# The last prototype stage of a two-layer transformer kernel, worked token tile by token tile, with dummy products ahead of it

## The chip, the cores and the metric

The kernel runs on all 8 cores of one Trainium2 chip. The batch of 16 sequences is split, two sequences to a core, and the cores do not talk to each other. The metric is device time in microseconds of the slowest core; lower is better. PE is the matrix engine (TensorE), DVE the vector engine, ACT the scalar engine, POOL is GpSimd, SP the engine that here only starts transfers. The clock of PE is granted by the chip: in the profile 1.00 is 2.4 GHz and 0.50 is 1.2 GHz.

## The reference, cut to what matters

Six layers follow each other on x (16 sequences of 512 tokens, 128 wide): a gated mixture of experts, a latent attention, the mixture again, a prototype layer, a local attention, and the same prototype layer again. The change is in the last of them, for the second of a core's two sequences.

```python
def _L1_ffn_ref(x, prototypes, B, A, bias, temp):        # 32 prototypes, rank 16
    d2 = x2 + p2[None, :] - 2.0 * (xf @ prototypes.T)
    w = jax.nn.softmax(-jnp.sqrt(jnp.maximum(d2, 0.0)) / t, axis=1)
    topw, topi = jax.lax.top_k(w, 2)
    topw = topw / jnp.sum(topw, axis=1, keepdims=True)
    for tslot in range(2):
        h = jnp.einsum('nri,ni->nr', B[idx], xf)
        y = jnp.einsum('nor,nr->no', A[idx], h) + bias[idx]
        out = out + wt * y
...
x = x + 0.5 * _L1_ffn_ref(_layernorm(x, axis=-1), ...)
```

## The kernel before, in words

A core keeps its two sequences in SBUF as `x_res`, eight token tiles of 128 tokens (four to a sequence, `NT = 4`). The prototype layer is the class `Proto`. It is run four times on a core, as uses 0 to 3: uses 0 and 1 are the first prototype layer for the two sequences, uses 2 and 3 the last one. `LAST` is 3. Uses 0 to 2 are woven into the attention layers as side work: each is a list of 64 ticks, and each engine's program takes ticks as it goes through its own slots. Use 3 comes when all else is done, so it stands alone at the end of the program, and each engine simply walks through ticks 0 to 63. The tick numbers therefore set only the order of instructions on each engine; semaphores do the rest.

What use 3 does, by engine and by the lines of the profile:

- norm of the four tiles (DVE L119 to L168, POOL L157), their transposition (PE L177), copy to `proto_xnT` (ACT L182);
- distances (PE L646, L649, ACT L580), the two nearest prototypes and their weights `proto_w` (DVE L469 to L544, POOL L604 and L607, ACT L585);
- beside that, PE multiplies each tile by all 512 columns of B (`down`, L617), into four banks of their own for use 3;
- PE transposes `proto_w` (L654), ACT copies it to `proto_wT` (L588);
- DVE multiplies a tile's 512 products by its weights (`weigh`, L484) into one of two buffers `proto_hw`; PE transposes them in four pieces (`turn`, L630), ACT copies the result to `proto_hwT` (L592);
- PE makes the bias product of all four tiles at once, 512 columns (L669), and adds to it, in the same bank, four products per tile with A (`up`, L636);
- DVE adds the bank of all four tiles to `x_res` (`add`, L490), and SP stores the sequence, 256 KB, in one transfer (L2228).

A product of 128x128 float32 shows in the profile as two matmul rows, a transposition as one, and one of 512 columns as two long rows. `keep_warm` (L50) makes products of the identity with itself whose result nobody reads; the mixture layer has them at a few places. Every use shares the tuple of ticks that stands in `Proto`; in it the order of use 3 on PE is: three `turn`, bias, `up` 0, `turn` 3, `up` 1 to 3.

Of the kernel before, what the change touches and what calls it, by code (L numbers as in the profile page):

```python
# [14 lines left out]
ALU = mybir.AluOpType  # L15
# [3 lines left out]
P = 128  # L19
# [396 lines left out]
        return tick  # L416


class Proto:


# [6 lines left out]
    def __init__(self, nc, sb, m):  # L428
        self.nc, self.m = nc, m
        self.norm = Norm(nc, sb, m, "proto")  # L430
        t = lambda name: sb("proto_" + name, [P, NT, NPROTO])
        self.x2 = sb("proto_x2", [P, NT])
        self.d2, self.eq, self.rest, self.key = t("d2"), t("eq"), t("rest"), t("key")
        self.first, self.second, self.w = t("first"), t("second"), t("w")
        self.dist = sb("proto_dist", [P, 2, NT])
        self.small = sb("proto_small", [P, 10, NT])
        self.wT = sb("proto_wT", [P, P])
        self.hw = sb("proto_hw", [P, 2, NPROTO, RANK])
        self.hwT = sb("proto_hwT", [P, NR // P, L])
        self.squares_out = self.hwT[:, 0, :].rearrange("p (k d) -> p k d", d=D)  # L440
        self.xnT = sb("proto_xnT", [P, L])
        s = lambda name, per=1: Signal(nc, "proto_" + name, per)
        self.cross, self.sq, self.pair_done, self.dist_done = s("cross_products"), s("xn_squares"), s("two_smallest"), s("distances")
        self.gap, self.e_done, self.w_done = s("distance_gap"), s("second_exp"), s("weights")
        self.wt_ps, self.wt_sb = s("weightsT"), s("weightsT_copied")
        self.h, self.hw_done, self.ht, self.ht_sb = s("down", NT), s("down_weighted", NT), s("downT", NT), s("downT_copied", NT)
        self.o, self.done = s("up"), s("x_added")
        self.near = s("distances_squared")
        self.top = Chain(nc, "proto_nearest_steps", 14)

    def down_bank(self, use, k):
        return self.m.main[k] if use == self.LAST else self.m.side[0]

    def norm_bank(self, use):
        return self.m.main[0] if use == self.LAST else self.m.side[0]

    def turn_bank(self, use, k):
        return self.m.main[NT + k % 2] if use == self.LAST else self.m.side[1]

    def vector(self, dve):  # L460
# [31 lines left out]
        def tick(use, b, t):  # L492
            if t == 0:
                if use and use != self.LAST:

                    dve.wait_ge(self.done.sem, self.done.at(use - 1))
                dve.wait_ge(*m.x_for_proto[use])
                norm.vector_partials(use, b, (NT - 1,) if use == self.LAST else (0, 1))
            elif t == 1:
                if use != self.LAST:  # L500
                    norm.vector_partials(use, b, (2, 3))
            elif t == 2:
                norm.vector_sums(dve, use)
            elif t == 3:
                norm.vector_mean(dve, use)
            elif t == 4:
                norm.vector_var(dve, use)
            elif t in (9, 10):
                norm.vector_apply(dve, use, b, ((0, 1), (2, 3))[t - 9])
                if t == 10 and use == self.LAST:  # L510

                    add(use - 1, b - 1)
            elif 20 <= t < 25:
                if t == 20:
                    dve.wait_ge(self.near.sem, self.near.at(use))
                    top.begin(use)
                smallest(d2[:, :, :], first[:, :, :], 0, top, t - 20)
            elif t == 25:
                dve.wait_ge(top.sem, top.step())
                nc.vector.scalar_tensor_tensor(self.rest[:, :, :], first[:, :, :], BIG, d2[:, :, :], ALU.mult, ALU.add).then_inc(top.sem, 1)  # L520
            elif 26 <= t < 31:
                if t == 26:
                    dve.wait_ge(top.sem, top.step())
                smallest(self.rest[:, :, :], second[:, :, :], 2, self.pair_done, t - 26)
            elif t == 34:
                dve.wait_ge(self.dist_done.sem, self.dist_done.at(use))
                nc.vector.tensor_tensor(small[:, 4, :], self.dist[:, 1, :], self.dist[:, 0, :], ALU.subtract).then_inc(self.gap.sem, 1)
            elif t == 37:

                dve.wait_ge(self.pair_done.sem, self.pair_done.at(use))  # L530
                dve.wait_ge(self.e_done.sem, self.e_done.at(use))
                nc.vector.tensor_scalar(small[:, 6, :], small[:, 5, :], 2.0, 2.0, ALU.mult, ALU.add).then_inc(top.sem, 1)
            elif t == 38:
                nc.vector.tensor_tensor(second[:, :, :], second[:, :, :], bc(small[:, 5, :], 2, NPROTO), ALU.mult).then_inc(top.sem, 1)
            elif t == 39:
                dve.wait_ge(top.sem, top.step())
                nc.vector.reciprocal(small[:, 7, :], small[:, 6, :]).then_inc(top.sem, 1)
            elif t == 40:
                dve.wait_ge(top.sem, top.step())
                nc.vector.tensor_tensor(first[:, :, :], first[:, :, :], second[:, :, :], ALU.add).then_inc(top.sem, 1)  # L540
                top.step()
            elif t == 41:
                dve.wait_ge(top.sem, top.step())
                nc.vector.tensor_tensor(self.w[:, :, :], first[:, :, :], bc(small[:, 7, :], 2, NPROTO), ALU.mult).then_inc(self.w_done.sem, 1)  # L544
            elif t in self.WEIGH_AT:
                if t == self.WEIGH_AT[0]:
                    dve.wait_ge(self.w_done.sem, self.w_done.at(use))
                weigh(use, self.WEIGH_AT.index(t))
            elif t == 63 and use != self.LAST - 1:
                add(use, b)  # L550
        return tick

    def scalar(self, act):
# [9 lines left out]
        def tick(use, b, t):  # L563
# [19 lines left out]
            elif t == 35:  # L583
                act.wait_ge(self.gap.sem, self.gap.at(use))
                nc.scalar.activation(self.small[:, 5, :], self.small[:, 4, :], ACT.Exp, scale=m.neg_inv_t[:, 0:1]).then_inc(self.e_done.sem, 1)  # L585
            elif t == 44:
                act.wait_ge(self.wt_ps.sem, self.wt_ps.at(use))
                nc.scalar.copy(self.wT[:, :], m.side[1][:, 0:P]).then_inc(self.wt_sb.sem, 1)  # L588
            elif t in self.BACK_AT:
                k = self.BACK_AT.index(t)  # L590
                act.wait_ge(self.ht.sem, self.ht.at(use, k + 1))
                nc.scalar.copy(self.hwT[:, :, k * P:(k + 1) * P],  # L592
                               self.turn_bank(use, k).rearrange("p (c t) -> p c t", t=P)).then_inc(self.ht_sb.sem, 1)
# [16 lines left out]
    def tensor(self, pe):  # L610
# [9 lines left out]
        def turn(use, k):  # L620
            pe.wait_ge(self.hw_done.sem, self.hw_done.at(use, k + 1))
            free = k - 1 if use == self.LAST else k
            if free > 0:

                pe.wait_ge(self.ht_sb.sem, self.ht_sb.at(use, free))
            elif k == 0:
                pe.wait_ge(self.wt_sb.sem, self.wt_sb.at(use))
            flat = self.hw[:, k % 2].rearrange("p n r -> p (n r)")
            for q in range(NR // P):
                last = nc.tensor.transpose(self.turn_bank(use, k)[:, q * P:(q + 1) * P], flat[:, q * P:(q + 1) * P], m.ident[:, :])  # L630
            last.then_inc(self.ht.sem, 1)

        def up(use, k):
            pe.wait_ge(self.ht_sb.sem, self.ht_sb.at(use, k + 1))
# [6 lines left out]
        def tick(use, b, t):  # L641
            if t == 12:
                norm.tensor(pe, use, self.norm_bank(use))
            elif t == 16:
# [5 lines left out]
                                            m.protoT[:, :], start=False, stop=(k == NT - 1), skip_group_check=True)  # L650
                last.then_inc(self.cross.sem, 1)
            elif t == 43:
                pe.wait_ge(self.w_done.sem, self.w_done.at(use))
                nc.tensor.transpose(m.side[1][:, 0:P], self.w[:, :, :].rearrange("p k n -> p (k n)"),  # L654
                                    m.ident[:, :]).then_inc(self.wt_ps.sem, 1)
            for k in range(NT):
                if t == self.TURN_AT[k]:
                    turn(use, k)
                if t == (self.DOWN_AT[0] if use == self.LAST else self.DOWN_AT[k]):
                    down(use, k)  # L660
            if t == self.UP_AT[0]:

                pe.wait_ge(self.hw_done.sem, self.hw_done.at(use))
                if use == self.LAST:

                    pe.wait_ge(self.done.sem, self.done.at(use - 1))
                if use == 0:
                    pe.wait_ge(m.proto_b_loaded, 16 * NT)
                nc.tensor.matmul(m.side[0], self.wT[:, :], m.proto_b[:, :, :].rearrange("p k o -> p (k o)"),  # L669
                                 start=True, stop=False, skip_group_check=True)  # L670
            for k in range(NT):
                if t == self.UP_AT[k]:
                    up(use, k)
        return tick


# [1410 lines left out]
def program(nc, x_in, Wq0, Wkv_down, Wk_up, Wv_up, Wout0, gate_w, gate_b, expert_w, expert_b,  # L2087
# [4 lines left out]
    with ctx:  # L2092
# [128 lines left out]
        with ExitStack() as stack:  # L2221
            local.allocate(allocator(stack))
            with nc.Block() as block:
                @block.sync
                def _(sp):
                    for b in range(NB):
                        sp.wait_ge(proto.done.sem, proto.done.at(2 + b))
                        sp.dma_start(out[b].rearrange("(k p) d -> p k d", p=P), m.x[:, b * NT:(b + 1) * NT, :]).then_inc(stored, 16)  # L2228
                    sp.wait_ge(stored, 16 * NB)

                @block.gpsimd
                def _(pool):
# [50 lines left out]
```

## Time and profile before

| | |
|---|---|
| median of three timed runs | 459.29 us (456.89 to 459.81) |
| profiled execution, its own time | 457.71 us |
| its slowest core, first to last instruction | 456.2 us (core 1) |
| spans of the eight cores | 450.6 to 456.2 us |
| PE busy on core 1 | 382.6 us (84%) |
| DVE, ACT, POOL busy | 223.4, 248.5, 161.9 us |
| mean granted clock, by core | 0.913 to 0.931 |

The time of an execution lies 1.5 us above the span of its slowest core. Where nothing else is said, rows are of core 1 of the profiled execution, with times from the start of its span. The cores reach the same instruction up to 6 us apart, since each has its own pattern of full and half clock.

### The profile page before, as it was taken

How to read it: one execution, taken by the hardware profiler on the slowest of the kernel's cores; microseconds unless marked ns; L12 is line 12 of the kernel's file. 1: busy time of each engine (PE TensorE's matmuls, PEld its weight loads, DVE VectorE, ACT ScalarE, POOL GpSimd, SP SyncE). 2: the span in 40 equal slices, each digit the busy share in tenths (PEclk: the TensorE clock that was granted, in tenths of full speed). 3: DMA queues.
4: the chain of work that ended last, by engine and by line, in shares of the span. 5: the costliest groups of instructions: out<-in, count | busy, mean ns of one | idle time of the engine just before them, and what ended most of it. 6: DMA issues, size and time to landing. Idle time of an engine off the chain costs nothing. (4 is left out here: it accounts for less than half of the span.)

```text
span 456.2 us, 11359 instructions; the slowest of 8 cores (450.6 to 456.2 us)
## 1 busy us (share of the span) xinstructions
PE 382.6 (84%) x3673; PEld 285.7 (63%) x3673; DVE 223.4 (49%) x643; ACT 248.5 (54%) x892; POOL 161.9 (35%) x228
## 2 busy tenths in 40 slices
PE   4997569988987998799787749888879999989956
PEld 4884345656865676665565537546568877876835
DVE  2114546665566358356775184564543244454351
ACT  1225257887767688558681122665526575774222
POOL 5204104867544466526762010252112211241010
PEclk9999556999999999699999959995989999999987
DMA  5640003122155263021000000000000000000000
GB/s 169 133 155 7 0 15 78 32 65 53 43 134 145 60 200 97 19 68 26 3 1 1 1 1 2 0 3 2 1 2 1 2 3 1 3 3 2 1 24 23
DMA packets 20520, 18.01 MB, mean 39 GB/s; under 512 B 7536, under 2 KB 15536, under 8 KB 20208
## 3 DMA queue, kind: packets, MB, share of 16 engines
q1 hardware_dynamic: 17584, 13.10, 11.0%
q10 hardware_dynamic: 2880, 4.19, 3.0%
q8 instruction: 31, 0.51, 0.5%
q14 instruction: 25, 0.20, 0.1%
HBM read 7.32 MB, written 2.62 MB: 22 GB/s over the span
## 5 line engine op out<-in xcount | busy, mean ns | idle before, releaser
L1443 POOL TENSOR_TENSOR latent_p<-latent_p,latent_rinv 128x512 f32<-128x512 f32 (+1 forms) x96 | 83.6, 899 | 80.2 <-DVE latent_rinv L1311 80.2
L1386 ACT ACTIVATE latent_p<-bank,latent_nmax 128x128 f32<-128x128 f32 (+3 forms) x128 | 67.6, 541 | 18.7 <-DVE latent_nmax L1306 18.2
L1306 DVE TENSOR_REDUCE latent_nmax<-bank 128x1 f32<-128x384 f32 (+3 forms) x88 | 54.5, 636 | 24.8 <-PE bank L1520 24.5
L1518 PE MATMUL bank<-latent_stack,q_stack 128*128 128x128 f32 (+3 forms) x128 | 53.0, 465 | 15.8 <-ACT latent_p L1386 10.0
L1530 PE MATMUL bank<-ident,latent_p 128*128 128x128 f32 x320 | 44.7, 282 | 4.8 <-POOL latent_p L1443 3.0
L1762 POOL TENSOR_TENSOR local_p<-local_p,local_rinv 128x256 f32<-128x256 f32 x32 | 19.8, 620 | 77.4 <-DVE local_rinv L1810 77.4
L1910 ACT ACTIVATE local_p<-bank,local_nmax 128x65 f32<-128x65 f32 x128 | 38.7, 326 | 11.6 <-DVE local_nmax L1805 11.6
L1394 ACT COPY latent_pT<-bank 128x512 f32<-128x512 f32 x56 | 32.5, 595 | 21.0 <-PE bank L1530 20.6
L1518 PEld LDWEIGHTS bank<-latent_stack,q_stack 128*128 128x128 f32 x128 | 27.3, 215 | 25.7 <-issue 25.4
L1530 PEld LDWEIGHTS bank<-ident,latent_p 128*128 128x128 f32 x320 | 36.2, 146 | 7.8 <-issue 7.4
L371 PE MATMUL bank<-expert_w,moe_xnT 128*128 128x512 f32 x64 | 34.3, 629 | 3.0 <-DVE x_res L236 1.5
L236 DVE SCALAR_TENSOR_TENSOR x_res<-bank,moe_w,x_res 128x128 f32<-128x128 f32 x64 | 22.3, 349 | 17.8 <-PE bank L371 13.6
L1520 PE MATMUL bank<-causal,identb 128*128 128x128 bf16 x128 | 30.4, 244 | 0.0
L2058 PE MATMUL bank<-M,local_zT 128*128 128x128 f32 x256 | 30.2, 276 | 0.0
L2058 PEld LDWEIGHTS bank<-M,local_zT 128*128 128x128 f32 x256 | 29.6, 194 | 0.0
L1910 ACT ACTIVATION_READ_ACCUMULATOR local_p<-bank,local_nmax 128x1 f32 x128 | 27.7, 217 | 0.0
L1386 ACT ACTIVATION_READ_ACCUMULATOR latent_p<-bank,latent_nmax 128x1 f32 x128 | 27.5, 215 | 0.0
L1746 ACT COPY local_zT<-bank 128x512 f32<-128x512 f32 x32 | 17.4, 604 | 18.1 <-PE bank L2041 17.8
L313 ACT ACTIVATE moe_part<-bank,moe_w 128x128 f32<-128x128 f32 x64 | 19.0, 377 | 13.6 <-PE bank L371 13.6
L1545 PE MATMUL bank<-latent_pT,lat 128*32 128x128 f32 x640 | 24.5, 281 | 1.6 <-issue 0.6
L2041 PE MATMUL bank<-local_pT,xwin 64*128 64x512 f32 (+1 forms) x64 | 20.4, 554 | 4.0 <-DVE local_pT L1735 4.0
L50 PE MATMUL bank<-ident 128*128 128x128 f32 x118 | 20.2, 327 | 3.6 <-POOL ident L783 2.8
(233 smaller groups left out, 753.1 us busy)
## 6 DMA issues: line engine op xcount, KB each, us to landing
q_stack<-q_high SPq DMA_DIRECT2D x56, 64.0 KB, 2.0
q_stack<-q_low SPq DMA_DIRECT2D x56, 64.0 KB, 2.0
Wqk<-in_L_attn_w_qkv SPq DMA_DIRECT2D x2, 512.0 KB
products_per_g<-fold_buf ACTq DMA_DIRECT2D x1, 1024.0 KB, 6.1
rows_per_h<-products_per_g ACTq DMA_DIRECT2D x1, 1024.0 KB, 6.0
products_per_h<-fold_buf ACTq DMA_DIRECT2D x1, 1024.0 KB, 4.2
x_res<-in_L_attn_x_bld SPq DMA_DIRECT2D x2, 256.0 KB, 3.3
expert_w<-in_L_ffn_expert_w SPq DMA_DIRECT2D x1, 512.0 KB, 8.6
```

The costliest lines, as they stand in the source:

```text
L236: nc.vector.scalar_tensor_tensor(xk, m.side[0][:, e * D:(e + 1) * D], w[:, k, e:e + 1], xk, ALU.mult, ALU.add).then_inc(mix.sem, 1)
L371: nc.tensor.matmul(m.side[half], self.xnT[:, k * P:(k + 1) * P], m.expert_w[:, half * L:(half + 1) * L], start=True, stop=True).then_inc(s ...
L1306: nc.vector.tensor_reduce(self.nmax[:, u % 2, j0:j1], self.scored(u, beat), AX.X, ALU.max, negate=True).then_inc(self.mx.sem, 1)
L1386: nc.scalar.activation(self.p[:, u % self.PBUFS, j, 0:n], self.scored(u, beat)[:, j - j0, :], ACT.Exp, bias=self.nmax[:, u % 2, j:j + 1], ...
L1394: nc.scalar.copy(self.pT[:, u % 2, k, :], self.bank(job)).then_inc(self.back[False].sem, 1)
L1443: last = nc.gpsimd.tensor_tensor(pu, pu, bc(self.rinv[:, u % 4, j:j + 2], 2, end - start), ALU.mult)
L1518: nc.tensor.matmul(bank[:, j - j0, :], self.qS[:, (b * NG + g) % 2, j, qb * P:(qb + 1) * P], self.latS[:, b, 0:(qb + 1) * P], start=True, ...
L1520: last = nc.tensor.matmul(bank[:, j - j0, qb * P:(qb + 1) * P], m.identb[:, :], m.causal[:, :], start=False, stop=True, skip_group_check=True)
L1530: last = nc.tensor.transpose(bank[:, j * P:(j + 1) * P], self.p[:, u % self.PBUFS, j, k * P:(k + 1) * P], m.ident[:, :])
L1545: last = nc.tensor.matmul(bank[j * LD:(j + 1) * LD, 0:P], self.lat[:, b, k, :], self.pT[:, u % 2, k, j * P:(j + 1) * P], start=(k == 0), s ...
L1910: last = nc.scalar.activation(self.p[:, v % self.PBUFS, g, u % 2 * KW:(u % 2 + 1) * KW], self.scored(u)[:, g, :], ACT.Exp, bias=self.nmax[ ...
L2058: last = nc.tensor.matmul(bank[:, 0:D], self.zT[:, h, k * P:(k + 1) * P], m.M1[:, h, :], start=False, stop=(h == H - 1))
```

## The change

For use 3 alone there is an order of its own, `ProtoLast`. Each tile has its own bias product of 128 columns (`last_up`, in four parts), written to the tile's own bank (the one its `down` product has just left), its four products with A, its own addition to `x_res`, and the output is stored in two transfers of two tiles (128 KB) each. `turn` of tile 0 no longer waits for the copied weights; the first bias product does. Ahead of the transposition of the weights, and behind the wait for the addition of use 2, stand 14 dummy products of 128x128. Uses 0 to 2 keep their order.

```diff
+class ProtoLast:
+    WEIGH_AT, DOWN_AT, TURN_AT, BACK_AT, UP_AT = (44, 45, 46, 47), (36, 36, 36, 36), (45, 46, 48, 50), (45, 46, 47, 48), (47, 49, 51, 52)
+    WARM = 14
...
+    def last_up_bank(self, k):
+        return self.m.main[k][:, 0:D]
...
-            elif t == 63 and use != self.LAST - 1:
+            elif t == 63 and use < self.LAST - 1:
                 add(use, b)
+            elif t == 63 and use == self.LAST:
+                for k in range(NT):
+                    dve.wait_ge(self.last_o.sem, k + 1)
+                    xk = m.x[:, b * NT + k, :]
+                    nc.vector.tensor_tensor(xk, xk, self.last_up_bank(k), ALU.add).then_inc(self.last_done.sem, 1)
...
-            elif k == 0:
+            elif k == 0 and use != self.LAST:
                 pe.wait_ge(self.wt_sb.sem, self.wt_sb.at(use))
...
+        def last_up(k):
+            if k == 0:
+                pe.wait_ge(self.wt_sb.sem, self.wt_sb.at(self.LAST))
+            pe.wait_ge(self.hw_done.sem, self.hw_done.at(self.LAST, k + 1))
+            nc.tensor.matmul(self.last_up_bank(k), self.wT[:, :], m.proto_b[:, k, :], start=True, stop=False, skip_group_check=True)
+            pe.wait_ge(self.ht_sb.sem, self.ht_sb.at(self.LAST, k + 1))
+            for q in range(NR // P):
+                last = nc.tensor.matmul(self.last_up_bank(k), self.hwT[:, q, k * P:(k + 1) * P], m.AT[:, q, :],
+                                        start=False, stop=(q == NR // P - 1), skip_group_check=True)
+            last.then_inc(self.last_o.sem, 1)
...
             elif t == 43:
+                if use == self.LAST:
+
+                    pe.wait_ge(self.done.sem, self.done.at(use - 1))
+                    keep_warm(nc, m, m.side[0], ProtoLast.WARM)
                 pe.wait_ge(self.w_done.sem, self.w_done.at(use))
...
-                if use == self.LAST:
-
-                    pe.wait_ge(self.done.sem, self.done.at(use - 1))
...
+                    for k in (0, 2):
+                        sp.wait_ge(proto.last_done.sem, k + 2)
+                        sp.dma_start(rows[1][:, k:k + 2, :], m.x[:, NT + k:NT + k + 2, :]).then_inc(stored, 16)
+                    sp.wait_ge(stored, 16 * 3)
```

How this stands on PE at the end of the program, first before: L654 transposes the weights, L630 is `turn`, L669 the bias product, L636 `up`.

```order
L617 MATMUL bank<-BT,proto_xnT 128x512 x4
L654 MATMUL bank<-ident,proto_w 128x128
L630 MATMUL bank<-ident,proto_hw 128x128 x12
L669 MATMUL bank<-proto_b,proto_wT 128x512
L636 MATMUL bank<-AT,proto_hwT 128x128 x4
L630 MATMUL bank<-ident,proto_hw 128x128 x4
L636 MATMUL bank<-AT,proto_hwT 128x128 x12
```

And now on PE, where the lines are numbered anew: L687 transposes the weights, L648 is `turn`, L655 a tile's bias product, L658 its `up`.

```order
L635 MATMUL bank<-BT,proto_xnT 128x512 x4
L50 MATMUL bank<-ident 128x128 x14
L687 MATMUL bank<-ident,proto_w 128x128
L648 MATMUL bank<-ident,proto_hw 128x128 x8
L655 MATMUL bank<-proto_b,proto_wT 128x128
L658 MATMUL bank<-AT,proto_hwT 128x128 x4
L648 MATMUL bank<-ident,proto_hw 128x128 x4
L655 MATMUL bank<-proto_b,proto_wT 128x128
L658 MATMUL bank<-AT,proto_hwT 128x128 x4
L648 MATMUL bank<-ident,proto_hw 128x128 x4
L655 MATMUL bank<-proto_b,proto_wT 128x128
L658 MATMUL bank<-AT,proto_hwT 128x128 x4
```

The third `turn` and the fourth moved between the `up` groups of the tiles, and a last L655 with its L658 ends the program as before an `up` did. On DVE at the same place, first before (L484 weighs, L490 adds):

```order
L544 TENSOR_TENSOR proto_w<-proto_first,proto_small 128x128 [waits proto_nearest_steps]
L484 TENSOR_TENSOR proto_hw<-bank,proto_w 128x512 [waits proto_weights,proto_down]
L484 TENSOR_TENSOR proto_hw<-bank,proto_w 128x512 [waits proto_down]
L484 TENSOR_TENSOR proto_hw<-bank,proto_w 128x512 [waits proto_down,proto_downT] x2
L490 TENSOR_TENSOR x_res<-x_res,bank 128x512 [waits proto_up]
```

and now (L497 weighs, L568 adds):

```order
L557 TENSOR_TENSOR proto_w<-proto_first,proto_small 128x128 [waits proto_nearest_steps]
L497 TENSOR_TENSOR proto_hw<-bank,proto_w 128x512 [waits proto_weights,proto_down]
L497 TENSOR_TENSOR proto_hw<-bank,proto_w 128x512 [waits proto_down]
L497 TENSOR_TENSOR proto_hw<-bank,proto_w 128x512 [waits proto_down,proto_downT] x2
L568 TENSOR_TENSOR x_res<-x_res,bank 128x128 [waits proto_last_up] x4
```

The order on DVE is the same; the one addition of 512 columns is four of 128, each with its own wait.

## Rows read from the trace of the kernel before

**Rows 1.** Spans and mean granted clock of the cores.
```profile
core 1: 456.2 us, clock 0.921
...
core 3: 454.1 us, clock 0.916
```
**Rows 2.** Chain that ended last, its end on core 1: start us, us, what.
```profile
442.12 0.30 DVE proto_w L544
...
442.56 0.46 PE bank L654
...
443.38 0.16 issue
443.54 1.94 PE bank L630 x8
...
445.67 1.09 PE bank L630 x4
446.76 1.81 PE bank L669 x2
...
449.56 0.44 PE bank L630 x4
450.00 2.69 PE bank L636 x24
...
452.79 0.69 DVE x_res L490
```
**Rows 3.** Stretches of core 1: length, busy of PE, PEld, DVE, ACT, POOL, granted clock, DMA.
```profile
440.00:442.00 2.00, 0.00 (x0) 0.00 (x0) 1.37 (x7) 0.30 (x1) 0.18 (x1) 0.96 0.00 0
448.00:449.00 1.00, 1.00 (x6) 0.63 (x5) 0.00 (x0) 0.00 (x0) 0.00 (x0) 0.67 0.00 0
```
**Rows 4.** PE in order of time: start, us, line, tiles, count, idle before.
```profile
427.78 1.02 PE L669 MATMUL bank<-proto_b,proto_wT 128*128 128x512 f32 x2
435.18 3.68 PE L617 MATMUL bank<-BT,proto_xnT 128*128 128x512 f32 x8
```
**Rows 5.** The same place on core 5, in the chain that ended last there.
```profile
440.75 0.70 DVE proto_hw L484
...
441.70 1.84 PE bank L630 x8
```
**Rows 6.** Two stretches of core 5, columns as in rows 3.
```profile
441.00:442.00 1.00, 0.33 (x3) 0.33 (x3) 1.00 (x2) 0.27 (x1) 0.00 (x0) 0.91 0.00 0
...
445.00:446.00 1.00, 1.00 (x4) 0.41 (x4) 0.00 (x0) 0.51 (x1) 0.00 (x0) 0.88 0.00 0
```
**Rows 7.** PE on dummy products elsewhere on core 1, in order of time.
```profile
2.80 4.18 PE L50 MATMUL bank<-ident 128*128 128x128 f32 x18 [2.80 <-POOL ident L783]
43.98 0.91 PE L50 MATMUL bank<-ident 128*128 128x128 f32 x6 [0.82 <-ACT AT L831]
```
**Rows 8.** ACT and DVE in order of time on core 1, the same columns.
```profile
428.03 0.59 ACT L592 COPY proto_hwT<-bank 128x512 f32<-128x512 f32 x1 [4.22 <-PE bank L630]
427.61 0.29 DVE L1829 TENSOR_TENSOR x_res<-x_res,bank 128x128 f32<-128x128 f32 x1 [3.13 <-PE bank L2058]
432.92 0.69 DVE L490 TENSOR_TENSOR x_res<-x_res,bank 128x512 f32<-128x512 f32 x1 [1.15 <-PE bank L636]
```
**Rows 9.** The store's issue, and transfers: KB each, median us from issue to landing.
```profile
453.56 0.39 SPq L2228 DMA_DIRECT2D out<-x_res  x1
out<-x_res SPq DMA_DIRECT2D x2, 256.0 KB, 2.3
q_stack<-q_high SPq DMA_DIRECT2D x56, 64.0 KB, 2.0
```
**Rows 10.** Core 1, columns as in rows 3: behind six dummies, and latent attention.
```profile
45.80:46.00 0.20, 0.00 (x0) 0.00 (x0) 0.10 (x2) 0.00 (x0) 0.00 (x0) 0.72 0.00 0
226.80:230.20 3.40, 1.88 (x13) 1.50 (x13) 3.10 (x11) 2.31 (x8) 1.95 (x2) 1.00 0.00 0
230.20:233.60 3.40, 2.72 (x25) 1.78 (x23) 3.02 (x5) 3.40 (x16) 3.18 (x4) 1.00 0.02 5
```

More of the change, by code:

```diff
@@ L447, in __init__ @@
         self.o, self.done = s("up"), s("x_added")
+        self.last_o, self.last_done = s("last_up", NT), s("last_x_added", NT)
         self.near = s("distances_squared")
@@ L452, in down_bank, with on @@
         return self.m.main[k] if use == self.LAST else self.m.side[0]
+    def on(self, use):
+        return ProtoLast if use == self.LAST else self
     def norm_bank(self, use):
         return self.m.main[0] if use == self.LAST else self.m.side[0]
+    def last_up_bank(self, k):
+        return self.m.main[k][:, 0:D]
     def turn_bank(self, use, k):
@@ L544, in tick @@
                 nc.vector.tensor_tensor(self.w[:, :, :], first[:, :, :], bc(small[:, 7, :], 2, NPROTO), ALU.mult).then_inc(self.w_done.sem, 1)
-            elif t in self.WEIGH_AT:
-                if t == self.WEIGH_AT[0]:
+            elif t in self.on(use).WEIGH_AT:
+                if t == self.on(use).WEIGH_AT[0]:
                     dve.wait_ge(self.w_done.sem, self.w_done.at(use))
-                weigh(use, self.WEIGH_AT.index(t))
-            elif t == 63 and use != self.LAST - 1:
+                weigh(use, self.on(use).WEIGH_AT.index(t))
+            elif t == 63 and use < self.LAST - 1:
                 add(use, b)
+            elif t == 63 and use == self.LAST:
[3 more added lines that the diff above has]
+                    nc.vector.tensor_tensor(xk, xk, self.last_up_bank(k), ALU.add).then_inc(self.last_done.sem, 1)
         return tick
@@ L588, in tick @@
                 nc.scalar.copy(self.wT[:, :], m.side[1][:, 0:P]).then_inc(self.wt_sb.sem, 1)
-            elif t in self.BACK_AT:
-                k = self.BACK_AT.index(t)
+            elif t in self.on(use).BACK_AT:
+                k = self.on(use).BACK_AT.index(t)
                 act.wait_ge(self.ht.sem, self.ht.at(use, k + 1))
@@ L656, in tick @@
             for k in range(NT):
-                if t == self.TURN_AT[k]:
+                if t == self.on(use).TURN_AT[k]:
                     turn(use, k)
-                if t == (self.DOWN_AT[0] if use == self.LAST else self.DOWN_AT[k]):
+                if t == (self.on(use).DOWN_AT[0] if use == self.LAST else self.on(use).DOWN_AT[k]):
                     down(use, k)
-            if t == self.UP_AT[0]:
+            if t == self.on(use).UP_AT[0] and use != self.LAST:
                 pe.wait_ge(self.hw_done.sem, self.hw_done.at(use))
-                if use == self.LAST:
-                    pe.wait_ge(self.done.sem, self.done.at(use - 1))
                 if use == 0:
@@ L671, in tick @@
             for k in range(NT):
-                if t == self.UP_AT[k]:
-                    up(use, k)
+                if t == self.on(use).UP_AT[k]:
+                    last_up(k) if use == self.LAST else up(use, k)
         return tick
@@ L2225, in _ @@
                 def _(sp):
[L2226 to L2229, printed above, removed]
+                    rows = [out[b].rearrange("(k p) d -> p k d", p=P) for b in range(NB)]
+                    sp.wait_ge(proto.done.sem, proto.done.at(2))
+                    sp.dma_start(rows[0], m.x[:, 0:NT, :]).then_inc(stored, 16)
+                    for k in (0, 2):
+                        sp.wait_ge(proto.last_done.sem, k + 2)
+                        sp.dma_start(rows[1][:, k:k + 2, :], m.x[:, NT + k:NT + k + 2, :]).then_inc(stored, 16)
+                    sp.wait_ge(stored, 16 * 3)
                 @block.gpsimd
```

## The prediction, as it was put on record

> **What bounds the kernel now.** I read the cores' spans first, then the chain that ended last, then the granted clock along its end, and only then single instructions. The spans say whose time counts: core 1 [rows 1]. Its execution took 457.71 us, 1.51 us more than that span, and all sums below are made against 457.71.
>
> Since the changed stage is the last of the program and nothing runs beside it, each of its waits stands bare in the time. The end of the chain [rows 2] shows what it is made of. Up to 442.42 it is DVE's short steps to the weights; the change touches none of them. From there it is PE nearly without a break, to 452.74, then one DVE addition and the store.
>
> Now the clock: it is 0.96 in the mean of 440 to 442 and 0.67 in that of 448 to 449 [rows 3]. With two levels this means that it fell at about 441.84 and rose at about 448.66. PE had been without work since 438.86, the end of its `down` products [rows 4]. So the last stage begins at 1.2 GHz, and 6.8 us pass at it. That is seen in the chain too: the bias product takes 1.81 us there (0.90 for each of its two rows), while the same two rows stand at 1.02 in use 2, and the eight `down` rows make 3.68, so about 0.45 each [rows 2, 4].
>
> **The new chain, with full clock.** From rows at full clock: four transpositions 0.44 us, eight `up` rows 0.89 to 0.90 (24 take 2.69) [rows 2], so one tile's bias product, two such rows, 0.22.
>
> - Weights' transposition: starts at 442.56 as before.
> - `turn` 0: needs tile 0 weighed. On core 5, where the clock was still full, the weighing took 0.70 and PE began 0.25 after its end, and that was 0.97 behind the transposition of the weights, as on core 1 [rows 2, 5]. So the wait for `proto_wT` which the change takes from it gives nothing: start 443.53, end 443.97.
> - `turn` 1: DVE weighs tiles 0 and 1 back to back, the second ends about 443.88, and with the 0.25 PE may start at 444.13 and ends at 444.57.
> - Bias 0: 444.57 to 444.79. ACT has copied `turn` 0 (begun 0.09 after its last result as in use 2, 0.59 long [rows 8]) at about 444.81; with 0.16 from ACT to PE [rows 2], `up` 0 runs from 444.97 to 445.87.
> - Then PE has its input always in time: `turn` 2 0.44, bias and `up` 1 1.12, `turn` 3 0.44, bias and `up` 2 1.12, bias and `up` 3 1.12. The sum is 4.24: 450.11. I checked the tightest waits: tile 2 is weighed by 445.0 and needed at 445.87; the copy of `turn` 2 ends near 447.2 and is needed at 448.1; that of `turn` 3 ends near 448.7, needed at 449.2.
> - The last addition is of 128 columns, 0.29 against 0.69 [rows 8, 2], with 0.15 before it for the product's end and the semaphore: it ends at about 450.55. Before, it ended at 453.48. **That is 2.9 us.**
>
> In parts: the pieces of 1.94, 1.09 and 1.81 that ran at half clock become 1.04 (with the wait for tile 1), 0.44 and 0.88 [rows 2], which is 2.5 us; the smaller addition brings the 0.4; the short waits that go and those that come cancel. Cutting the bias in four changes no column count; it costs nothing but is what lets a tile end by itself.
>
> **The store.** The first half leaves while PE works on tiles 2 and 3, and is hidden by 4.5 us of PE work (bare, it would cost the 0.39 that one issue takes [rows 9]). The last transfer is 128 KB instead of 256. Transfers of 64 KB take 2.0 us to landing and this one 2.3 [rows 9], so halving it is worth 0.1 to 0.3; if its issue of 0.39 halves too, 0.2 more. I take 0.3, in bounds of 0 and 0.5.
>
> **The dummies.** They start when the `down` products end, at 438.7; the wait ahead of them, for the addition of use 2, has been met since 433.61 [rows 8]. Queued behind them is the weights' transposition, wanted at 442.56, and for it waits ACT. 14 products are 28 rows. Six such rows at full clock took 0.91 us, thus 0.13 each with the start taken off, or 0.112 by the `up` rows [rows 7, 2]: 3.1 to 3.6 us, an end between 441.8 and 442.3. Hidden, with 0.2 to 0.7 to spare. The three additions of the first tiles on DVE stand behind the last weighing, each waits for its own tile and nothing but the next addition stands behind it; cover is PE's work again.
>
> Sum: 2.9 + 0.3 = **3.2 us**, 457.71 to 454.5. The three timed runs and the profiled one are 456.89, 457.71, 459.29 and 459.81, with 458.5 in the middle, so the profiled one lies 0.8 below the middle and 1.6 below the stated median. I forecast 458.5 - 3.2 = **455.3 us**.
>
> **Rivals.**
>
> A, *the clock falls behind the dummies*. Between the end of the dummies and `up` 0, some 3 us, PE has only nine transpositions and a bias product, in three separate pieces. The profile has both answers. Behind six dummy products that ended at 44.9 the clock was falling 1.0 us later (0.72 in 45.8 to 46.0), while in 226.8 to 230.2 PE was busy for 1.88 of 3.40 us and the clock stayed, 1.00 in what follows too [rows 7, 10]. For the price I take the shorter of the half-clock times that the cores show at this place, that of core 5 from 441.8 to 445.2 [rows 6]: 3.4 us at half clock in a part where PE is the bound, so 1.7 us come back, and the gain is 1.5 us (457.0 in the middle). The Trainium skill, TensorE: Matmul & The Clock Gate, Part 4 (PE-mode transpose), says that transposing products do not count as PE work for the clock gate. By that rule the pieces after the dummies are nearly idle time for the clock, and this rival would be the forecast. The rows here speak half for it: the transpositions of 443.54 to 446.76 passed without lifting the clock, which rose 1.9 us later, behind the bias product [rows 2, 3].
>
> B, *the dummies do not hold the clock at all*, or run at half themselves: it falls at 441.84 as now. Then `turn` 0 starts at 443.53, two turns and the bias take 2.15, `up` 0 follows at once with 1.72 to 447.4, `turn` 2 ends at 448.27, and the rest, 3.8 us at full clock after a bit at half, ends at 452.2. The addition ends at 452.6: gain 0.9, with the store 1.2 (457.3). Against it: PE is now busy exactly where it was idle when the clock fell.
>
> C, *the dummies overrun, and it gets slower*. At the start of the program 18 such rows took 4.18 us, 0.23 each [rows 7]. 28 of them at that price are 6.5 us, from 438.7 to 445.2, and everything behind starts 2.6 us late. If the clock stays half until near 448.7 as now, PE ends at about 454.3 in place of B's 452.2, and with addition and store the time is 1.0 us above before (459.5); if it came back only after the end, up to 2.7 more. It decides where the overrun is above B's gain of 1.2, that is from 0.18 per row. Against it: the clock is full where they start, and the row of six says 0.13.
>
> D, *the gain does not show in the slowest core*. On cores 3 and 5 the clock fell later relative to this stage, after the weights (core 5 had it full until `turn` had begun [rows 5, 6]), so they have less to win, about 2.1 us. Core 3 stands 2.1 below core 1 [rows 1]; it would come to 451.8 where core 1 comes to 453.0, so core 1 still decides. In another execution a core of that kind may be last: gain 2.1 to 2.3 (456.2).
>
> **How the numbers follow.** Full clock and core 1's kind last (the forecast): 0.5. A: 0.22. D: 0.16. B: 0.08. C: 0.04. The range: below, the best case is 3.7 (all bounds of the store, no waits) from an execution 1.6 below the middle: 453.2, and some noise: 452.9. Above, A and B with the middle give 457.0 and 457.3; I stop at 457.5, which leaves out C and the slow half of A and B in a high execution. A measurement of this kernel can tell about 1% from no change, which is 4.6 us. The forecast is 0.7%, near the mark: with medians that themselves move by 0.3 to 0.5%, I let 0.23 of the forecast's 0.5 and 0.05 of D's 0.16 come out beyond 1%; A and B almost none. On the slow side stand most of C and a stray median. So faster 0.28, same 0.69, slower 0.03.
>
> **What would show it.** In the profile after: 28 rows of L50 of about 0.11 to 0.13 us ending before the weights' transposition; clock 1.00 from 438 to the end of PE (A: 0.50 for 3.4 us from some point behind 444; B: 0.50 before 443); the first `turn` 0.97 behind the weights' transposition; about 7.6 us from that transposition to PE's end (10.1 before); a last addition of 0.29; and 2.2 to 2.5 us from the issue of the last store to the end (2.6 before). The forecast is wrong if the clock shows a half stretch on the slowest core, if the copies on ACT come later than `up` wants them, or if the store keeps its 2.3 us.

## The result and the profile after

| | before | changed |
|---|---|---|
| median, first comparison | 459.08 us (20 executions) | 457.00 us (20) |
| ratio, 95% interval | | 0.9951 (0.9927 to 0.9975) |
| median, on another chip | 458.30 us (30) | 455.65 us (12) |
| ratio, 95% interval | | 0.9944 (0.9916 to 0.9972) |
| mean span over all cores and executions, same chip | 453.6 us | 450.6 us |
| time less the longest span, mean | 1.55 us | 2.26 and 2.41 us |

By the interval of the first comparison the change wins 1.1 to 3.4 us, 2.2 in its middle; on the other chip 2.6. Forecast were a gain of 3.2 and a time of 455.3. The span of a core (from its first to its last instruction) became 3.0 us shorter, and something behind the span gave back 0.7 to 0.9. Executions in which the cores of one die ran longer at a lower clock are left out of ratios and means, not of the medians.

First the slowest core and its clock in the profile after, beside [rows 1].

```profile
core 4: 453.4 us, clock 0.928
```

The end of the chain on that core (start us, us, what), which answers to [rows 2]:

```profile
442.77 0.30 DVE proto_w L557
...
443.23 0.70 DVE proto_hw L497
443.94 0.14 issue
444.07 1.22 PE bank L648 x8
445.30 0.22 PE bank L655 x2
445.52 1.13 PE bank L658 x8
446.65 0.44 PE bank L648 x4
447.09 0.22 PE bank L655 x2
447.31 0.89 PE bank L658 x8
448.20 0.44 PE bank L648 x4
448.64 0.22 PE bank L655 x2
448.87 0.89 PE bank L658 x8
449.76 0.22 PE bank L655 x2
449.98 0.91 PE bank L658 x8
450.94 0.04 issue
450.98 0.29 DVE x_res L568
```

It is the order that was written: two `turn`, then bias and `up` of tile 0, and from there PE without a break. Every piece stands at its full-clock price; where [rows 2] has 1.81 for the bias product of all tiles there are four of 0.22. PE in order of time around the dummies (start, us, line, tiles, count, idle before):

```profile
439.33 3.29 PE L50 MATMUL bank<-ident 128*128 128x128 f32 x28
443.21 0.30 PE L687 MATMUL bank<-ident,proto_w 128*128 128x128 f32 x1 [0.58 <-DVE proto_w L557]
444.07 1.22 PE L648 MATMUL bank<-ident,proto_hw 128*128 128x128 f32 x8 [0.56 <-DVE proto_hw L497]
```

The 28 rows of dummies take 3.29 us, 0.11 each, and PE then waits 0.58 for the weights: they are hidden. And the clock, in stretches of the same core (columns as in [rows 3]), beside the 0.96 and 0.67 that stood there:

```profile
440.00:442.00 2.00, 2.00 (x20) 2.00 (x19) 1.20 (x7) 0.30 (x1) 0.82 (x1) 1.00 0.01 4
443.00:444.00 1.00, 0.30 (x1) 0.14 (x1) 0.83 (x3) 0.27 (x1) 0.00 (x0) 1.00 0.00 0
448.00:449.00 1.00, 1.00 (x11) 1.00 (x11) 0.29 (x1) 0.27 (x1) 0.00 (x0) 1.00 0.00 0
```

In 443 to 444 PE did 0.30 us of work, and the clock stayed at 1.00. It did so on all eight cores. From the start of the weights' transposition to the end of the last addition the stage takes 8.06 or 8.07 us on each of the eight; before it took 10.9 to 11.0 on six and 10.1 on cores 3 and 5. In the mean that is 2.66 us less.

The store: from the end of the last addition (451.27) to the end of the span (453.45) 2.18 us on core 4, 2.18 to 2.21 on all, before 2.67 to 2.69, so 0.49 less. Together with the stage that is 3.15 us in the mean, and the spans show it.

### The profile page after: what moved, and what is told of

The parts are those of the page before. It is cut to its first block and busy times, and to the rows that moved or that the text cites. A ratio compares the mean times of both kernels' runs of the same rounds, so it can differ in the third digit from the quotient of the medians.

```text
span 453.4 us, 11438 instructions; the slowest of 8 cores (447.2 to 453.4 us)
## 1 busy us (share of the span) xinstructions
PE 383.5 (85%) x3707; PEld 287.9 (63%) x3707; DVE 223.8 (49%) x646; ACT 248.2 (55%) x892; POOL 161.9 (36%) x228
## 5 line engine op out<-in xcount | busy, mean ns | idle before, releaser
L50 PE MATMUL bank<-ident 128*128 128x128 f32 x146 | 23.4, 317 | 3.6 <-POOL ident L813 2.8
L50 PEld LDWEIGHTS bank<-ident 128*128 128x128 f32 x146 | 21.6, 226 | 5.4 <-issue 5.2
```

The source lines that it names most:

```text
L50: nc.tensor.matmul(bank[:, 0:P], m.ident[:, :], m.ident[:, :], start=True, stop=True)
```

## The experiments

In the table the stage is the time from the start of the weights' transposition to the end of the last addition, for the eight cores of the profiled execution; the excess is an execution's time less its longest span, in the mean; the mean span is over all cores and executions, and stands as its difference from the kernel before on the same chip (there 453.6 to 454.1). In brackets behind a stage stands the number of cores.

| kernel | stage, us | mean span to before's | excess | ratio to before |
|---|---|---|---|---|
| before | 10.1 (2 cores), 10.9 to 11.0 (6) | 0 | 1.55 | |
| changed, again | 8.06 (8) | -3.0 | 2.41 | 0.9944 (0.9916 to 0.9972) |
| no dummies | 9.30 (4), 10.2 (4) | -0.7 | 1.68 | 0.9999 (0.9970 to 1.0028) |
| dummies only | 9.04 (3), 10.6 (5) | -0.3 | 1.55 | 1.0006 (0.9982 to 1.0029) |
| one store | 8.06 (8) | -3.2 | 2.34 | 0.9937 (0.9911 to 0.9964) |
| 7 dummies | 8.06 (6), 9.31 (2) | -3.0 | 1.79 | 0.9950 (0.9919 to 0.9980) |
| 10 dummies | 8.06 (6), 9.3 (2) | -2.6 | 1.72 | 0.9965 (0.9932 to 0.9997) |
| 28 dummies | 7.28 (8), begun 2.4 late | -1.9 | 1.54 | 0.9956 (0.9928 to 0.9984) |
| 4 wide dummies | 8.06 (8) | -3.0 | 2.34 | 0.9949 (0.9924 to 0.9975) |
| four stores | 8.06 (8) | -3.2 | 2.47 | 0.9942 (0.9915 to 0.9968) |
| changed + 10 early dummies | 8.06 (8) | -4.0 | 1.55 | 0.9909 (0.9864 to 0.9955) |
| the same again | 8.06 (8) | -3.5 | 1.57 | 0.9919 (0.9888 to 0.9951) |
| the same, four stores | 8.06 (8) | -3.7 | 1.75 | 0.9939 (0.9908 to 0.9971) |

A difference of mean spans is uncertain by 0.2 to 0.35 us (standard error). Kernels told of together below ran on one chip.

**The changed kernel again.** No edit.

> The changed kernel once more, unaltered. The profile gives 3.4 us less from the transposition of the weights to the end of the span than before on its slowest core (10.2 against 13.6), the median of the runs shown only 2.1 less. Theory 1: the stage really wins 3.4 on most cores (2.6 where the clock had fallen later), and the rest is the spread of the slowest of eight cores, whose spans differ by 6 to 9 us for reasons that lie ahead of this stage. Then the mean span over all cores and runs falls by 2.8 to 3.4, and the profile shows the clock full to the end on every core. Theory 2: in a part of the executions the clock still falls behind the dummies; then a profile should show a core with half clock behind 441, or the mean span falls by 2 or less.

Theory 1 held: the mean span fell by 3.0 (453.6 to 450.6), and the clock was full through the stage on all cores of this profile too. Of the excess neither theory said anything: it rose from 1.55 to 2.41. That, not a clock that falls, is where the rest of the gain went.

**No dummies.**

```diff
-    WARM = 14
+    WARM = 0
```

> The changed kernel with no dummy products, all else kept. Theory 1 (the dummies hold the clock, and most of the gain is the clock): PE idles 3.7 us, the clock falls as before, the stage from the weights' transposition to the end of the last addition takes about 10.1 us in place of 8.1 (before 10.9), the whole is 1.2 to 1.4 us below before and 2 above the change. Rival (order, small bias parts and the split store bring the gain): within 0.5 us of the change.

The clock fell on all eight cores. Core 0 shows for how long, in stretches:

```profile
444.00:445.00 1.00, 0.48 (x4) 0.51 (x4) 0.97 (x2) 0.27 (x1) 0.00 (x0) 0.88 0.00 0
445.00:448.00 3.00, 3.00 (x16) 2.91 (x16) 1.38 (x2) 1.17 (x2) 0.00 (x0) 0.50 0.00 0
448.00:449.00 1.00, 1.00 (x10) 1.00 (x10) 0.29 (x1) 0.13 (x1) 0.00 (x0) 0.92 0.00 0
```

Half clock for 3.4 us on the four cores whose stage takes 9.30; on the four where it takes 10.2 the clock falls ahead of the weights and stays at half for 6.8 us. The mean stage is 9.74: order, small bias products and small additions alone win 1.0 us of stage. The store in two parts is in this kernel too, and stage and store together come to 1.5; yet the mean span fell by only 0.7, and no run shows where the rest went. The gain in time that was expected, 1.2 to 1.4, did not show: 0.0, with an interval that ends at a gain of 1.4. Theory 1 holds for the mechanism, and its total was probably too high.

**Dummies only.** The kernel before, and ahead of its transposition of the weights:

```diff
+                if use == self.LAST:
+                    pe.wait_ge(self.done.sem, self.done.at(use - 1))
+                    keep_warm(nc, m, m.side[0], 14)
```

> The kernel before with 14 dummy products ahead of the transposition of the weights, and nothing else of the change. Theory 1: the pieces that were at half clock come down by 2.4 us; weights' transposition to the end of the addition 8.5 (10.9 before, 8.1 with the change), total 2.4 below before. Rival (the per-tile order is what keeps PE busy enough for full clock): the clock falls behind the dummies, and the gain is below 1.2.

The clock fell, as the rival has it, on five cores of eight, and in the time there is no gain. PE of core 0, in order of time:

```profile
437.47 0.30 PE L657 MATMUL bank<-ident,proto_w 128*128 128x128 f32 x1 [0.58 <-DVE proto_w L544]
438.44 1.12 PE L630 MATMUL bank<-ident,proto_hw 128*128 128x128 f32 x8 [0.67 <-DVE proto_hw L484]
440.12 0.95 PE L630 MATMUL bank<-ident,proto_hw 128*128 128x128 f32 x4 [0.56 <-DVE proto_hw L484]
440.86 1.92 PE L669 MATMUL bank<-proto_b,proto_wT 128*128 128x512 f32 x2
```

and the clock in two stretches of it:

```profile
440.00:441.00 1.00, 0.88 (x5) 0.91 (x6) 0.46 (x1) 0.24 (x1) 0.00 (x0) 0.64 0.00 0
...
443.00:444.00 1.00, 1.00 (x7) 1.00 (x7) 0.00 (x0) 0.00 (x0) 0.00 (x0) 0.65 0.00 0
```

It fell at 440.3, behind the dummies, and rose at 443.7. Between the two `turn` and the third stands a wait of 0.56 for DVE which in the new order is filled by the bias product and `up` of tile 0. The new order also brings forward the first product that is not a transposition: here it starts at 440.86, 4.0 us behind the end of the dummies (436.89), in the changed kernel 2.7 us behind it (442.62 to 445.30). Which of the two keeps the clock up no run separates. On core 2 the same rows ran without a fall, and the stage took 9.04, where theory 1 had 8.5. So at full clock the new order is still worth 1.0 us, 0.4 of it by the smaller last addition. And the parts of the change do not add up: the order alone wins 1.0 us of stage, the dummies alone 0.7, both 2.66. The dummies hold the clock to the weights, the order holds it from there.

**One store.** The second sequence in one transfer, behind all four additions:

```diff
-                    for k in (0, 2):
-                        sp.wait_ge(proto.last_done.sem, k + 2)
-                        sp.dma_start(rows[1][:, k:k + 2, :], m.x[:, NT + k:NT + k + 2, :]).then_inc(stored, 16)
+                    sp.wait_ge(proto.last_done.sem, NT)
+                    sp.dma_start(rows[1], m.x[:, NT:2 * NT, :]).then_inc(stored, 16)
```

> The changed kernel, but the second sequence stored in one transfer of 256 KB after the last addition. From the end of the last addition to the end of the span: 2.7 us as before if the size of the last transfer sets it (2.1 with the change), so 0.5 to 0.6 above the change. Rival, that the landing is a fixed time: 2.1 still.

From the last addition to the end of the span: 2.67 to 2.75 us on the eight cores, as before. The size of the last transfer sets it: 0.5 us for 128 KB. The mean span does not resolve it (3.2 below before, with two stores 3.0).

**7 and 28 dummies, 4 wide ones, four stores.** `WARM` is 7, or 28; or the dummies are four products of the identity with `m.BT`, 512 columns each; or SP stores each tile as it is added.

```diff
-                    keep_warm(nc, m, m.side[0], ProtoLast.WARM)
+                    for _ in range(4):
+                        nc.tensor.matmul(m.side[0], m.ident[:, :], m.BT[:, :, :].rearrange("p c r -> p (c r)"), start=True, stop=True)
```

> The changed kernel with 7 dummy products in place of 14. They end 1.6 us earlier, so PE is without work for about 2.2 us ahead of the weights' transposition in place of 0.6. Theory 1 (the clock holds as long as PE has some work in every stretch): some cores fall, some hold; stage 8.06 where it holds and 9.3 to 10.2 where it falls. Rival: half of them does as well as all, 8.06 on all eight cores. Theory of the records (an execution's time runs on behind the last instruction because PE's many short instructions are recorded more slowly than they run): time less longest span about 2.1, below the 2.3 of the change.

> The changed kernel with 28 dummy products in place of 14. At 0.113 us a row they take 6.4 us and end 2.6 us after the weights are ready: weights' transposition about 2.6 us late, the rest of the stage unchanged at full clock, mean core span 2.6 above the change and near that of before. Rival: the dummies' end and the next product overlap enough to hide a part, below 2. Theory of the records: time less longest span 2.5 or more; if it were the short tail alone, back to 1.6 to 1.9.

> The changed kernel with the second sequence stored in four transfers of one tile (64 KB), each as its tile is added. Last transfer 64 KB: from the last addition to the end of the span 1.9 in place of 2.2, if the size of the last one sets it as from 256 to 128 KB (0.5 less). Rival: the issue of about 0.4 us is fixed and tiles come 1.1 us apart, but the third is still being written when the last starts: 2.2 still. Total 0.1 to 0.3 below the change, not to be told from it by the time.

> The changed kernel with 4 dummy products of 512 columns in place of 14 of 128: 8 matmul rows of 0.43 in place of 28 of 0.113, nearly the same time on PE (3.5 against 3.3) with 20 weight loads and 20 matmuls fewer. Stage 8.06 and full clock on all cores by either theory. The execution's time lies 2.3 us above the longest span with the change and 1.55 before. Theory of the records: with fewer PE instructions ahead of the end it comes back to 1.6 to 1.9, and the time is 0.4 to 0.7 below the change. Rival, that the excess belongs to the end of the program itself (dense additions and stores): 2.3 still.

With 7 the clock held on six cores. Core 2 is one where it fell, behind a wait of 2.14 us (0.58 with 14):

```profile
440.76 1.72 PE L50 MATMUL bank<-ident 128*128 128x128 f32 x14
444.62 0.30 PE L687 MATMUL bank<-ident,proto_w 128*128 128x128 f32 x1 [2.14 <-DVE proto_w L557]
445.49 1.75 PE L648 MATMUL bank<-ident,proto_hw 128*128 128x128 f32 x8 [0.56 <-DVE proto_hw L497]
```

With 28 the dummies overran the weights: their transposition starts 2.4 us late, but the stage is 0.8 shorter, so its end comes 1.6 late, not 2.6: the rival, below 2, was right. The mean span is 1.9 below before, where the change is 3.0 below:

```profile
441.49 6.41 PE L50 MATMUL bank<-ident 128*128 128x128 f32 x56
447.74 0.27 PE L687 MATMUL bank<-ident,proto_w 128*128 128x128 f32 x1
447.85 1.04 PE L648 MATMUL bank<-ident,proto_hw 128*128 128x128 f32 x8
```

`turn` 0 follows the weights' transposition at once, since DVE had weighed the tiles meanwhile; its wait of 0.56 took up that much of the delay. Four stores end the span 1.89 to 1.92 behind the last addition, 0.3 below two; the time does not show it.

The theory of the records fell. Wide dummies have 20 matmul rows fewer and the same excess, 2.34; 28 dummies have the most and an excess of 1.54. What does go with the excess is a transfer of 16 KB in one piece on a queue that carries instructions; on core 0 the profile before has 31 of them and the one after 32. That it is PE's program is read from what moves it, the number of PE's products. In the first profile after, the span of core 4 ends at 453.4, and the last column (GB/s) shows 16 in the stretch of 1 us behind:

```profile
454.00:455.00 1.00, 0.00 (x0) 0.00 (x0) 0.00 (x0) 0.00 (x0) 0.00 (x0) 1.00 0.00 0
455.00:456.00 1.00, 0.00 (x0) 0.00 (x0) 0.00 (x0) 0.00 (x0) 0.00 (x0) 1.00 0.06 16
```

It starts at 455.18, 1.7 us behind the last instruction, and as far behind theirs on the other seven cores. It is there on most or all cores (six to eight of eight) of the kernels with 2.3 or more. Before, without dummies and with 7 there is no such transfer behind the span (excess 1.55, 1.68, 1.79); with dummies only and with 28 it comes within the stage (1.55, 1.54).

**Ten dummies early, and ten in place of fourteen.** The first lengthens the program ahead of the stage, at the start of the local attention; the second shortens the stage's own.

```diff
 class Local:
-    WARM = (0, 0)
+    WARM = (10, 0)
```

> The changed kernel with 10 further dummy products far ahead of the last stage: at the start of the local attention, where PE waits 6.3 us for DVE's normalised input (at 0.215 us a row and half clock they take 4.3 us of it, at full 2.3). In every profile of a kernel whose time lies 2.3 us above its longest span, most cores fetch 16 KB of PE's program (one transfer, instruction queue) 1.7 us behind the last instruction; where the excess is 1.5 to 1.8 there is none, or it comes earlier, in the stage. Theory of the fetch: a longer program ahead of the stage moves that fetch into it, and the excess falls from 2.3 to 1.5 to 1.6, as with 28 dummies. Rival: the excess belongs to the short last stage at full clock, and stays 2.3. Apart from it the spans: unchanged if these dummies do nothing for the clock, up to 2 us less if they hold it through the ten half-clock microseconds that stand there on every core.

> The changed kernel with 10 dummy products in place of 14: they end about 0.9 us earlier, 1.5 us ahead of the weights' transposition. Clock: held on all or all but one of the cores (7 held it on six of eight), stage 8.06 where held, mean core span within 0.3 of the change. Theory of the fetch: the program is shorter by 8 matmul rows; with 14 fewer rows there was no fetch behind the end and the excess was 1.8, so 1.8 or 2.3 with nothing between, going with whether the profile shows the fetch. Rival (the excess grows with the dummies' number): about 2.0.

With the early dummies the transfer moved into the stage. On core 4, whose weights' transposition starts at 445.34 and whose span ends at 455.6:

```profile
448.00:449.00 1.00, 1.00 (x12) 1.00 (x11) 0.34 (x2) 0.11 (x1) 0.00 (x0) 1.00 0.06 16
...
457.00:458.00 1.00, 0.00 (x0) 0.00 (x0) 0.00 (x0) 0.00 (x0) 0.00 (x0) 0.69 0.00 0
```

Behind the span the last column is 0, and the excess fell to 1.55 (1.50 to 1.59 over all executions), with the stage unchanged at 8.06. The rival, that the excess belongs to the short stage at full clock, is out. The early dummies also did something for the clock. Core 0 after the change, and then with them:

```profile
260.00:261.00 1.00, 0.00 (x0) 0.00 (x0) 0.71 (x6) 0.00 (x0) 0.00 (x0) 0.75 0.00 0
261.00:270.00 9.00, 4.40 (x12) 3.43 (x13) 7.63 (x15) 2.84 (x5) 2.28 (x2) 0.50 0.00 0
270.00:271.00 1.00, 1.00 (x5) 0.80 (x4) 0.46 (x1) 0.00 (x0) 0.00 (x0) 0.63 0.00 0
```

```profile
263.00:264.00 1.00, 0.00 (x0) 0.00 (x0) 1.00 (x1) 1.00 (x1) 0.50 (x1) 0.80 0.00 0
264.00:270.00 6.00, 5.04 (x12) 4.03 (x13) 4.75 (x9) 1.78 (x5) 0.00 (x0) 0.50 0.01 3
270.00:271.00 1.00, 1.00 (x5) 0.83 (x5) 0.55 (x5) 0.49 (x1) 0.00 (x0) 0.78 0.00 0
```

Half clock for 6.8 us in place of 10.2, and so on every core of the three profiles with early dummies. It is the fastest kernel of the study: 0.9909 and, the second time, 0.9919. With 10 dummies in place of 14 the clock fell on two cores of eight, one more than expected; the transfer stood behind the span still, but only 1.0 to 1.6 behind, and the excess was 1.51 to 2.06, in the mean 1.72: neither of the two values expected, nor the rival's 2.0.

**Early dummies, with four stores and alone once more.**

> The changed kernel with the 10 dummy products at the start of the local attention and with the second sequence stored tile by tile. Theory of the fetch: with the fetch inside the stage the 0.3 us that the stores by tile take off the span (and which the time did not show) come out: excess 1.55 on every run, from the last addition to the end of the span 1.9, mean core span 0.3 below the version with two stores. Rival: the many small stores have a cost of their own behind the span (the engine that issues them fetched 8 KB of its program there too), excess 1.8 or more.

> The changed kernel with the 10 dummy products at the start of the local attention once more, unaltered, on the same chip as the version with stores by tile: both theories as before for this kernel, excess 1.55, mean core span 449.5 to 450.2, ratio to before 0.990 to 0.994.

In the span the 0.3 us of the four stores are there (1.89 to 1.92 from the last addition to its end), in the time they are not. The excess is 1.75, and on every core an 8 KB transfer on another instruction queue stands 1.8 to 1.9 us behind the span; it stood there too in the first kernel with four stores and in none with two. So the rival, a cost of the stores behind the span, fits what happened; whether it is the longer program of SP or the stores themselves was not separated. Alone once more, the early dummies gave an excess of 1.57 and 0.9919, within what was expected; their mean span, 450.5, lies just above the 449.5 to 450.2 expected.

## Why the prediction was right, and where it was not

*The time.* Measured were 457.0 where 455.3 was forecast; 0.6 of the difference is that the kernel before had 459.1 and not the 458.5 that was taken, 1.1 that the gain was smaller. 457.0 is also the time that rival A had. The time alone would not tell the forecast from it; the clock in the profile does.

*The clock.* Right: the clock held through the stage on all 72 cores of the nine profiles with at least 14 small or 4 wide dummies and the new order. Rival A was a real one all the same. It happened on five of eight cores with the old order, and on two of eight with 7 and with 10 dummies. What the prediction did not see is that the order itself decides it. It put 2.5 us down to the clock and let the waits cancel; at full clock the old order takes 9.04, so of the 2.85 us that a core such as core 1 gained the clock alone is worth 1.9, and the order and the smaller addition 1.0.

*The rule on transposing products.* The prediction quoted the Trainium skill, TensorE: Matmul & The Clock Gate, Part 4, by which they do not count as PE work in the same way for the clock gate, and rival A would have been the forecast by it. In the changed kernel only transpositions, one bias product and two waits of about 0.6 stand between the dummies and `up` 0, and the clock never fell: what the prediction drew from the rule for the time did not come. The rule itself no run tests. The first product that is not a transposition begins 2.7 us behind the dummies, and that may have been soon enough; with dummies only it begins 4.0 us behind them, and there the clock did fall on five cores of eight, as it might by the rule.

*The stage.* Forecast 8.0 us from the weights' transposition to the end of the last addition, measured 8.06. In it terms were off and nearly cancelled. `turn` 0 begins 0.86 behind the transposition, not 0.97 as [rows 5] had it: its wait for the copied weights did cost 0.11, also where the chain named DVE; the kernel with dummies only, which keeps the wait, has 0.97 at full clock. Against that, the first two `turn` took 1.22 with the wait for tile 1, where 1.04 was allowed for, and `up` 0 took 1.13 where a wait and the work were to make 1.08.

*The dummies' length.* 3.29 us, inside the 3.1 to 3.6; hidden. Rival C's price per row, 0.23, was not met: 0.11. When 28 did overrun, the delay was 1.6 in place of 2.4, for the wait behind them gave way.

*The store.* Mis-sized: 0.3 was taken, 0.49 measured, at the bound of 0.5. From its issue (451.36) to the end of the span 2.09 us pass on core 4, where 2.2 to 2.5 were forecast. The row of 64 KB and 2.0 us from the q copies did not tell it; halving this very transfer takes 0.5 off, quartering it 0.3 more.

*The core that decides.* D was seen: cores 3 and 5 of the profile before had 0.8 less to win. It lowers the mean gain from 2.9 to 2.66. That stage and store together came to 3.15 where 3.2 was forecast is therefore partly luck: the one was 0.2 less, the other 0.2 more.

*What failed.* The step "Its execution took 1.51 us more than that span, and all sums below are made against 457.71" took that 1.5 for fixed. It rose to 2.3 with the transfer of PE's program, and this 0.7 to 0.9 is the gap between the 3.2 forecast and the 2.2 to 2.6 measured: 2.66 + 0.49 - 0.8 = 2.35. The direction was right; that 457.0 still lies within the stated range, which ended at 457.5, is owed to the room left there for rivals A and B and not to the sum.

What stays open: why a transfer behind the last instruction lengthens the execution at all; why the excess is 1.68 without dummies and 1.79 with 7, where no transfer stands behind the span; and why dummies and order alone, with 0.3 and 0.7 us off the mean span, show nothing in the time.

## What to carry to other kernels

Dummy products here kept TensorE's clock only as far as the next thin stretch, and it took the order behind them, which gives PE its work early, to hold it from there; test the two together, since each alone showed nothing in the time here. Look at the clock on all cores: with 7 and with 10 dummies it held on six of eight, and the slowest core of the profile was one of the two where it fell, though the ratio with 7, 0.9950, is no worse than with 14. And where an edit lengthens or shortens an engine's program near its end, compare the time less the longest span with before: a fetch of program behind the last instruction took back a quarter of the gain here, and shows in no engine's row.

## What the runs showed of the hardware that was not expected

A 16 KB transfer of PE's program can start 1.7 us behind the last instruction of a core, and the execution's time then ends 2.3 to 2.5 us behind the longest span (1.7 where it starts 1.0 to 1.6 behind), against 1.55 where it falls into the stage. Ten products of 128x128 more, some 180 us earlier in the program, moved it from 1.7 us behind the end to 3.5 us behind the weights' transposition. The end of the span comes 2.7 us behind the last addition with a last transfer of 256 KB, 2.2 with 128 KB and 1.9 with 64 KB.
